# One coarse sweep with the coupling in place of two, in an oscillator, attention and FFN kernel

**Profiler page.** How to read it: one execution, slowest core, us unless ns; L and a number is a source line. 1 busy time by engine, 2 the same in 40 slices (tenths; PEclk the granted TensorE clock), 3 DMA queues, 4 the chain that set the end, 5 groups by cost and what they waited for, 6 DMA issues and landing times.

```text
span 42.2 us, 758 instructions; the slowest of 8 cores (41.8 to 42.3 us)
## 1 busy us (share of the span) xinstructions
PE 34.3 (81%) x238; PEld 23.0 (54%) x238; DVE 21.8 (52%) x94; ACT 20.1 (48%) x60; POOL 8.7 (21%) x31
## 2 busy tenths in 40 slices
PE   0699999968799986897779985898798996999510
PEld 0232774654699834762748640872484754888100
DVE  1999737888994967546624034409301044800440
ACT  0936775483699750046620740223988308960000
POOL 4688480023599400002400000000000000000000
PEclk9999999999999999999999999999999999999999
DMA  0191799899997997997960000000000000000012
GB/s 0 26 288 66 225 229 279 232 200 69 56 223 217 264 295 233 427 310 326 442 248 31 8 0 0 0 0 0 0 0 0 0 0 0 8 16 0 0 53 71
DMA packets 1908, 5.11 MB, mean 121 GB/s; under 512 B 352, under 2 KB 1008, under 8 KB 1648
## 3 DMA queue, kind: packets, MB, share of 16 engines
q1 hardware_dynamic: 1760, 5.06, 45.3%
q10 hardware_dynamic: 144, 0.01, 0.2%
HBM read 4.93 MB, written 0.13 MB: 120 GB/s over the span
## 4 chain that ended last, share of the span: by engine, by line
PE 57%; DVE 25%; issue 7%; ACT 6%; DVEq 1%
PE psum L260 11%; PE psum L371 9%; PE psum L340 5%; PE psum L276 3%; PE psum L324 2%; PE psum L286 2%; PE psum L765 2%; PE psum L317 2%; DVE dq L737 2%; PE psum L823 2%; PE psum L299 2%; PE psum L825 2%; PE psum L348 2%; PE psum L282 2%; PE psum L304 2%
## 5 line engine op out<-in xcount | busy, mean ns | idle before, releaser
L260 PE MATMUL psum<-stir 128*128 128x512 f16 x23 | 9.1, 468 | 1.5 <-DVE stir L631 1.5
L260 PEld LDWEIGHTS psum<-stir 128*128 128x128 f16 x23 | 2.7, 122 | 3.2 <-DVE stir L631 1.5
L371 PE MATMUL psum<-w_dn,hid 128*128 128x256 f32 x16 | 3.7, 384 | 0.4 <-DVE hid L477 0.4
L371 PEld LDWEIGHTS psum<-w_dn,hid 128*128 128x128 f32 x16 | 3.0, 190 | 1.0 <-issue 0.6
L340 PE MATMUL psum<-w_gu,head 128*32 128x256 f32 x32 | 1.9, 381 | 0.2 <-DVE head L467 0.2
L777 PE MATMUL psum<-wkt,wqt 128*128 128x256 f32 x8 | 2.1, 380 | 0.0
L521 POOL TENSOR_SCALAR diag<-ident 128x128 f16<-128x128 f32 x6 | 1.9, 316 | 0.5
L777 PE MATMUL psum<-wo_sb,wvt 128*128 128x256 f32 x8 | 1.9, 386 | 0.0
L480 DVE TENSOR_TENSOR y<-psum,x 128x256 f32<-128x256 f32 x1 | 0.4, 425 | 2.9 <-PE psum L371 2.9
L484 POOL TENSOR_TENSOR resid<-xt,qtok 128x256 f32<-128x256 f32 x1 | 0.7, 722 | 5.7 <-ACT qtok L388 5.7
L559 ACT ACT_TABLE_LOAD x1 | 1.3, 1283 | 1.2 <-PEq L1011 1.2
(11 more groups left out here) (207 smaller groups left out, 84.8 us busy)
## 6 DMA issues: line engine op xcount, KB each, us to landing
w_gu<-in_w_gate_up_t SPq DMA_DIRECT2D x1, 2048.0 KB, 13.4
w_dn<-in_w_down_t SPq DMA_DIRECT2D x1, 1024.0 KB, 16.8
ct<-in_coupling_t SPq DMA_DIRECT2D x1, 256.0 KB, 2.8
wqt<-in_wq_t SPq DMA_DIRECT2D x1, 256.0 KB, 2.8
wkt<-in_wk_t SPq DMA_DIRECT2D x1, 256.0 KB, 3.9
wvt<-in_wv_t SPq DMA_DIRECT2D x1, 256.0 KB, 4.7
wo_sb<-in_wo SPq DMA_DIRECT2D x1, 256.0 KB, 5.2
xf<-in_x_feat SPq DMA_DIRECT2D x1, 128.0 KB, 2.3
```

Of the source, the lines that this page charges most:

```text
L260: mm(psum[:, to, :], stir[:, 0:P], stir[:, :], start=True, stop=True)
L371: last = mm(psum[:, Y_BANK, 0:N], hid[:, at, :], w_dn[:, at, :], start=(n == 0 and j == 0), stop=(n == len(GATED_OF) - 1 and j == HALF // ...
```

**Old kernel.**

| what | value |
|---|---|
| time, median of 3 | 44.22 us (44.13 to 44.53) |
| the profiled execution: its own time | 44.22 us |
| its span, slowest core | 42.3 us (all cores 41.8 to 42.3) |
| granted TensorE clock, all cores | 1.000 |
| busy: TensorE / VectorE / ScalarE / GpSimd | 34.3 / 21.8 / 20.1 / 8.7 us |
| chain that ended last | PE 57%, DVE 25%, issue 7%, ACT 6% |

**Reference program.**

```python
def _derivative(q, p, drive, coupling, bias):
    i_couple = jnp.tanh(q) @ coupling.T
    dq = q - q ** 3 / 3.0 - p + drive + i_couple + bias
    dp = EPSILON * (q + ALPHA - BETA * p)
    return (dq, dp)
# 128 steps of RK4, DT = 0.01, q0 = p0 = cond; the trace of q is kept
x = x + attention(oscillators(cond, cond, x, coupling, bias), qkv, o_proj, gamma, beta)
x = x + ffn(attention2(x, cond, Wq, Wk, Wv, Wo), w_gate_up, w_down)
```

**Change tried.** The coarse sweep without coupling is dropped and the one left has the coupling; the first guess gets a ramp from the bias. The coupling is fetched ahead of the tokens, and the attention weights are issued when both have landed. GpSimd makes the half-precision drive `d_16`, VectorE the half-precision coupling `c_16`; before, these were VectorE's and ScalarE's. The selector `sel` is built in the tail, the diagonals are spread over GpSimd and ScalarE, the correction's products are reordered so that the first half is complete earlier, and the settled bound of the end check goes from 2^-4 to 2^-3.5.

```diff
-PASSES = 3
+PASSES = 2
-WARM = [7, 1, 1, 1, 1]
+WARM = [6, 1, 1]
-SETTLED = 2.0 ** -4
+SETTLED = 2.0 ** -3.5
...
+            if not again:
+                nc.vector.tensor_reduce(sel8[:, :], ident[:, :].rearrange("p (h t) -> p t h", t=DK), AX_X, ALU.add).then_inc(sel_done, 1)
...
         def _(sp):
+            sp.dma_start(ct[:, :, :], coupling_t).then_inc(s["ct_in"], 16)
             sp.dma_start(xf[:, :, :], x_feat).then_inc(s["xf_in"], 16)
-            sp.dma_start(ct[:, :, :], coupling_t).then_inc(s["ct_in"], 16)
+            sp.wait_ge(s["ct_in"], 16)
             sp.wait_ge(s["xf_in"], 16)
             for dst, src in ((wqt, wq_t), (wkt, wk_t)):
...
+            pool.wait_ge(s["rate_done"], 1)
+            pool.wait_ge(s["t_done"], 1)
+            for c in range(NC):
+                nc.gpsimd.tensor_scalar(ramp[:, c, :], mid_t[:, :], bias_u[:, c:c + 1], None, ALU.mult).then_inc(s["ramp_done"], 1)
+            pool.wait_ge(s["rate_done"], 2)
+            pool.wait_ge(s["xf_in"], 16)
+            for c in range(NC):
+                nc.gpsimd.tensor_scalar(d_16[:, c, :], xf[:, c, :], bias_d[:, c:c + 1], None, ALU.add).then_inc(s["d_16_done"], 1)
...
             squares(0, v0[:, :, 1:M + 1])
+            tanhs(0, v0[:, :, 1:M + 1])
             act.wait_ge(s["zeroed"], 3)
             grows(0)
-            act.wait_ge(s["ct_in"], 16)
-            nc.scalar.activation(c_16[:, :, :], ct[:, :, :], ACT.Copy, scale=SHARE).then_inc(s["c_16_done"], 1)
...
-            for c in range(NC):
-                nc.vector.tensor_scalar(d_16[:, c, :], xf[:, c, :], bias_d[:, c:c + 1], None, ALU.add).then_inc(s["d_16_done"], 1)
+            dve.wait_ge(s["ct_in"], 16)
+            nc.vector.tensor_scalar(c_16[:, :, :], ct[:, :, :], SHARE, None, ALU.mult).then_inc(s["c_16_done"], 1)
             dve.wait_ge(s["cond_done"], 1)
-            dve.wait_ge(s["guess_done"], NC)
-            nc.vector.tensor_tensor(v0[:, :, 1:M + 2], guess[:, :, :], cond_u[:, :, None].to_broadcast([P, NC, M + 1]),
-                                    ALU.mult).then_inc(s["cmid_done"], 1)
+            for c in range(NC):
+                dve.wait_ge(s["ramp_done"], c + 1)
+                dve.wait_ge(s["guess_done"], c + 1)
+                stt(out=v0[:, c, 1:M + 2], in0=guess[:, c, :], scalar=cond_u[:, c:c + 1], in1=ramp[:, c, :], op0=ALU.mult,
+                    op1=ALU.add).then_inc(s["cmid_done"], 1)
...
-            coarse_steps(0)
-            carried_p(1, cq[:, 0, :, :])
-            dve.wait_ge(s["cmid_done"], 2)
-            cubes(1, cmid[:, 0, :, :])
-            nc.vector.tensor_reduce(sel8[:, :], ident[:, :].rearrange("p (h t) -> p t h", t=DK), AX_X, ALU.add).then_inc(s["sel_done"], 1)
-            coarse_steps(1)
+            (cadd, the scan to cq and cmid of the one sweep follow here)
...
             box(0, start=True)
-            box(1, start=True)
             mm(psum[:, 4, 0:N], diag[:, EIGHTH, :], d_16[:, :, :], start=True, stop=False)
-            keep_warm(2, WARM[1])
             pe.wait_ge(s["cp_done"], 1)
             coarse_add(0, MINUS_P, cp[:, 0, :, 1:M + 1])
+            pe.wait_ge(s["c_16_done"], 1)
+            pe.wait_ge(s["cth_done"], 1)
+            for k in range(NC):
+                coarse_products(0, k, cth[:, 0, k, :])
             pe.wait_ge(s["ccub_done"], 1)
             coarse_add(0, EIGHTH, ccub[:, 0, :, :], stop=True).then_inc(s["cps_done"], 1)
...
             pe.wait_ge(s["qk_in"], 16 * 2)
             fold(7, 0, wqt, wkt)
...
+            to_token_major(0)
+            pe.wait_ge(s["th_done"], 1)
+            for m in range(NC):
+                coupled(0, m)
+            to_token_major(1)
...
+            stepped(0)
+            pe.wait_ge(s["th_done"], NC)
+            coupled(1, 0)
+            pe.wait_ge(s["m3_done"], 1)
+            slowed_and_curbed(0)
+            stepped(1)
+            coupled(1, 1)
+            slowed_and_curbed(1)
```

More of the change, by code:

```diff
@@ L64 @@
 UNIT_E = 2.0 / STEP * UNIT_F
-PASSES = 3
-MID_UNIT = [UNIT_C, 2.0 * UNIT_C, 2.0 * UNIT_C]
+PASSES = 2
+MID_UNIT = [UNIT_C, 2.0 * UNIT_C]
 KEEP_P = math.exp(-EPS_P * BETA * STEP)
@@ L139, in fhn_attention_ffn @@
         np_row, id_kept, kept, m3 = [sb(n, [P, T]) for n in ("np_row", "id_kept", "kept", "m3")]
-        bias_d, v_rate, cond_u, cond_f, p_start, decay = [
-            sb(n, [P, NC]) for n in ("bias_d", "v_rate", "cond_u", "cond_f", "p_start", "decay")]
+        bias_d, bias_u, v_rate, cond_u, cond_f, p_start, decay = [
+            sb(n, [P, NC]) for n in ("bias_d", "bias_u", "v_rate", "cond_u", "cond_f", "p_start", "decay")]
         still = sb("still", [P, NC, T])
@@ L146, in fhn_attention_ffn @@
         c_16 = sb("c_16", [P, NC, N], F16)
-        guess, v0 = sb("guess", [P, NC, M + 1]), sb("v0", [P, NC, M + 2])
-        cq = sb("cq", [P, PASSES - 1, NC, M + 2])
-        cmid = sb("cmid", [P, PASSES - 1, NC, M])
+        guess, ramp = sb("guess", [P, NC, M + 1]), sb("ramp", [P, NC, M + 1])
+        v0 = sb("v0", [P, NC, M + 2])
+        cq = sb("cq", [P, NC, M + 2])
+        cmid = sb("cmid", [P, NC, M])
         csq = sb("csq", [P, PASSES, NC, M])
@@ L156, in fhn_attention_ffn @@
         cgrow = sb("cgrow", [P, PASSES, NC, M + 2])
-        cadd = sb("cadd", [P, PASSES - 1, NC, M + 2])
+        cadd = sb("cadd", [P, NC, M + 2])
         fgrow, fadd = sb("fgrow", [P, NC, T]), sb("fadd", [P, NC, T])
@@ L219, in fhn_attention_ffn @@
                  "zeroed consts diags id_done rows_done t_done np_done kept_done m3_done sel_done "
-                 "cond_done decay_done guess_done starts_done rate_done still_done d_16_done stir_done c_16_done "
+                 "cond_done decay_done guess_done starts_done rate_done still_done d_16_done stir_done ramp_done late_diags turn_diag_done c_16_done "
                  "cmid_done csq_done cth_done cp_done ccub_done cgrow_done cps_done cadd_done cq_done "
@@ L435, in tail_dve @@
             nc.vector.tensor_scalar(km[:, :], km[:, :], NEG, None, ALU.mult).then_inc(s["km_done"], 1)
+            if not again:
+                dve.wait_ge(sel_done, 1)
+                nc.vector.tensor_copy(sel[:, :].rearrange("p (n r) -> p n r", n=TILES)[:, :, 0:DK],
+                                      sel8[:, None, :].to_broadcast([P, TILES, DK])).then_inc(sel_done, 1)
             dve.wait_ge(s["z_psum"], 1)
@@ L519, in _ @@
             pool.wait_ge(s["consts"], 1)
-            for i, times in enumerate(DIAGS):
-                nc.gpsimd.tensor_scalar(diag[:, i, :], ident[:, :], times, 0.0, ALU.mult, ALU.add).then_inc(s["diags"], 1)
+            for i in (EIGHTH, BOX, MINUS_P):
+                nc.gpsimd.tensor_scalar(diag[:, i, :], ident[:, :], DIAGS[i], 0.0, ALU.mult, ALU.add).then_inc(s["diags"], 1)
             nc.gpsimd.memset(cgrow[:, :, :, 0:2], 0.0).then_inc(s["zeroed"], 1)
-            pool.wait_ge(s["cond_done"], 2)
-            nc.gpsimd.tensor_copy(cadd[:, :, :, 0], v0[:, None, :, 0].to_broadcast([P, PASSES - 1, NC])).then_inc(s["starts_done"], 1)
-            nc.gpsimd.tensor_copy(cadd[:, :, :, 1], cond_u[:, None, :].to_broadcast([P, PASSES - 1, NC])).then_inc(s["starts_done"], 1)
             nc.gpsimd.memset(eadd[:, :, 0:2], 0.0).then_inc(s["zeroed"], 1)
             nc.gpsimd.memset(dq[:, :, :], 0.0).then_inc(s["zeroed"], 1)
+            pool.wait_ge(s["rate_done"], 1)
[6 more added lines that the diff above has]
+                nc.gpsimd.tensor_scalar(d_16[:, c, :], xf[:, c, :], bias_d[:, c:c + 1], None, ALU.add).then_inc(s["d_16_done"], 1)
+            pool.wait_ge(s["cond_done"], 2)
+            nc.gpsimd.tensor_copy(cadd[:, :, 0], v0[:, :, 0]).then_inc(s["starts_done"], 1)
+            nc.gpsimd.tensor_copy(cadd[:, :, 1], cond_u[:, :]).then_inc(s["starts_done"], 1)
             pool.wait_ge(s["cond_done"], 3)
@@ L531, in _ @@
                 nc.gpsimd.tensor_scalar(to[:, :], ident[:, :], times, 0.0, ALU.mult, ALU.add).then_inc(s["id_done"], 1)
-            nc.gpsimd.affine_select(out=causal[:, :], in_=causal[:, :], compare_op=ALU.is_ge, fill=MASKED,
-                                    base=0, pattern=[[-1, T]], channel_multiplier=1).then_inc(s["consts"], 1)
             last = PASSES - 1
-            pool.wait_ge(s["cq_done"], last)
-            nc.gpsimd.tensor_tensor(fall[:, :, :], cq[:, last - 1, :, 1:M + 1], cq[:, last - 1, :, 2:M + 2], ALU.subtract).then_inc(s["fall_done"], 1)
+            pool.wait_ge(s["ccub_done"], PASSES)
+            nc.gpsimd.tensor_tensor(fall[:, :, :], cq[:, :, 1:M + 1], cq[:, :, 2:M + 2], ALU.subtract).then_inc(s["fall_done"], 1)
             pool.wait_ge(s["fall_done"], 1)
@@ L543, in _ @@
                 nc.gpsimd.tensor_tensor(less[:, c, :], q_end[:, c, 0:T], q_end[:, c, 1:T + 1], ALU.subtract).then_inc(s["less_done"], 1)
-            pool.wait_ge(s["cth_done"], PASSES - 1)
+            pool.wait_ge(s["cth_done"], PASSES)
             nc.gpsimd.tensor_tensor(th_sq[:, :, :], cth[:, last, :, :], cth[:, last, :, :], ALU.mult).then_inc(s["th_sq_done"], 1)
@@ L547, in _ @@
```

(105 more changed lines are left out.)

**Forecast.** Up to the tokens' fine solution, one dependent chain through VectorE, ScalarE and TensorE was taken to bound the kernel, with no engine full. Sum: 44.2 - 1.8 + 0.2 - 0.3 + 0.5 = 42.8 us, range 42.1 to 43.6 us.

**Effect.** The kernel now needs 1.9% more time.

The changed kernel takes 45.26 us (median of 4, 44.87 to 45.57) against 44.21 us before: ratio 1.0193, 95% interval 1.0118 to 1.0268. It is slower by about 0.85 us by the ratio (1.05 us by the medians), where 1.4 us less was forecast. The ratios compare means without the slow executions, those over 1.5% above the fastest of the same kernel or with one die behind the other; medians and ranges are of all executions. The profiled execution took 45.34 us; core 1, one of the three with the longest span, shows 43.5 us against 42.3.

The account below looks back on a forecast made before the run.

Parts of the forecast that it names:

- Removing one coarse sweep saves 1.79 us: Coarse solution: its two middle points begin 1.79 us apart, all on the path, including 0.29 us for the selector's reduction.
- The start costs 0.2 us: Before the only sweep left: coupling first, its conversion on VectorE (0.6 us), drive later on GpSimd; charged 0.2 us.
- The new order of the correction's products saves 0.3 us: Behind the sweep: the new order of products frees the correction's first half earlier, minus 0.3 us.
- The attention weights, issued later, cost 0.5 us: Issued about 0.7 us later, key weights land near 9.2 us; their fold delays the first transposition; 0.5 us charged.
- The strongest way to the other side: At 8 to 17 us, a weights wait and fewer fillers lower TensorE's clock: 2.5 us more, about 45.3 us; slower 0.07.
- The rest of the kernel is the same chain shifted: End of the kernel: the same chain, only shifted, as its large weights had landed long before use.

**Why the prediction was wrong.**

The forecast was 42.8 us, the measured time 45.26 us, and the direction was wrong too. The main cause of the slower kernel is TensorE's pace: the drive came 2.3 us later than before (its sums began at 6.76 and not at 4.42 us), TensorE sat idle for 2.6 us between its filler products and these sums, and on five of the eight cores the products then ran at the 1.2 GHz pace (0.43 us for a 512-column product and not 0.21) until about 10 to 12 us; on two more they reached full pace and fell back at about 8.5 us. With six more filler products in that gap and nothing else changed the kernel took 43.96 us, ratio 0.996 to the kernel before and not 1.019. The reverse holds as well: the kernel before with five fillers fewer at the start was 1.1% slower. The second cause is that two GpSimd steps in series make the drive late, 0.8 us. Point by point:

- *Removing one coarse sweep saves 1.79 us.* Right as a mechanism and in size. With the tokens fetched first, drive and ramp on VectorE and eight fillers, the middle point that feeds the fine sweep began 1.72 us earlier than before on the same core (6.62 and not 8.34 us), and four cores of the fastest execution had spans of 40.6 or 40.7 us against 42.2 usual before. As a whole that kernel didn't gain (median 44.68 us): a late coupling or late weights held up other cores.
- *The start costs 0.2 us.* This step failed, and it is the term that cost the forecast its gain. The middle point that feeds the fine sweep began at 8.29 us and not at 8.43, so the start gave back 1.65 of 1.79 us. Three pieces in series made most of it: the small inputs landed at 4.11 and not at about 3.4 us, since 256 KB of coupling now left ahead of the tokens (with twelve fillers, putting the tokens first again brought them from 3.75 to 4.05 us back to 3.05 to 3.7 us); GpSimd took 1.03 us for a ramp of 33 columns per half; and then 1.20 us for the drive, for which VectorE took 0.58 us before. From the drive's sums to the middle point it then took 1.53 us at the low pace, against 1.37 us on a core at full pace. The forecast priced the coupling's conversion, took the small inputs as unmoved and gave the ramp no price. With ramp and drive both on VectorE and ten fillers the time was 43.41 us, ratio 0.978 against 0.996 with fillers and GpSimd: 0.8 us for the two GpSimd steps.
- *The new order of the correction's products saves 0.3 us.* Wrong. From the start of the fine sweep's sum to the second scan of the correction it took 14.73 - 9.76 = 4.97 us before, and 14.29 - 9.25 = 5.04 us after on a core at full pace (14.42 - 9.38 = 5.04 with the twelve fillers). The products that were moved forward wait 0.18 us for the tanh. The sum of the first half comes 0.2 us earlier behind the fine sweep's sum (3.71 and not 3.92 us), that of the second half, which ends the chain, no earlier (4.72 and not 4.68 us).
- *The attention weights, issued later, cost 0.5 us.* Wrong here: they were issued 1.2 us later and not 0.7, but landed 4.3 us after their issue and not 5.2, at 9.05 us, and TensorE reached them at 10.5. Where the start is earlier the wait appears on some cores: 0.2 us with ten fillers and both steps on VectorE, 0.8 us with twelve fillers and the tokens fetched first, 1.4 us with eight fillers, the tokens first and both steps on VectorE.
- *The strongest way to the other side.* It named the right mechanism, TensorE at the lower clock, with 45.3 us, but at 7% and for the wrong reason: a wait for the weights behind 8 us; the forecast's own sum had no term for it. The idle stretch was the one ahead of the first sums. That its time meets the measured one is luck: it put 2.5 us on the clock, which cost about 1.0 us, and the rest was the late start. A forecast that had followed the drive's lateness would have seen that one filler fewer and a later drive open a gap where before the fillers ended at 4.63 us, with the sums ready.
- *The rest of the kernel is the same chain shifted.* Right: the second scan of the correction starts 1.22 us later (15.95 against 14.73), and the last instruction of the chain 1.24 us later (42.04 against 40.80).

In sum, by the ratios, the gap between forecast (42.8 us, 0.968) and result (1.019) is 2.3 us: about 1.0 us pace and 0.8 us GpSimd. The rest, some 0.5 us, wasn't separated. The later small inputs (0.7 us at the start of the chain), the reordering that brought nothing (0.3 us) and, in the kernel with ten fillers, the fillers that hold TensorE until 5.9 us with the drive ready at 5.2 are the candidates, argued and not shown alone. That the pace cost may itself vary by core is seen in one execution of the changed kernel, where core 6 kept to 41.9 us with a drive only 0.2 us earlier than that of core 1, whose span was 43.5 us.

**What to carry to other kernels.**

When a step near the start is moved to another engine or behind another transfer, follow its time to the first product that needs it, and then look at what TensorE does meanwhile: idle time there can be paid twice, once as a delay and once as products at half pace. Fillers mend the second, but too many of them are a delay of their own: ten or twelve at the low pace lasted until 5.9 to 6.7 us on several cores, past a drive that was ready at 5.2 or 5.5 us. Price every new small instruction by a row of the same engine and kind; a ramp of 33 columns can cost more than a conversion of 512. On eight cores the slowest counts, so a gap that disturbs only some cores sets the time.

**What was unexpected of the hardware.**

- The granted clock of the profile can read 1.00 while products run at 1.2 GHz: between 9.0 and 10.5 us core 1 showed 1.00 and core 4 showed 0.50, and both took 1.91 us for the fold that takes 1.03 us at 2.4 GHz (core 1's began at 10.5 us, and its clock still read 1.00 there). It is so in the kernel before as well: the clock row is full from the start, while the seven fillers there took 3.17 us, 0.45 us each. The mean of 1.000 for all its cores doesn't mean that they ran at 2.4 GHz from the start.
- With the drive on VectorE and six fillers, an idle stretch of 0.51 us went with the low pace at 7.1 us on one core, and one of 0.67 us with the full pace at 6.8 us on another. The length of the gap alone doesn't tell what a core gets.
- GpSimd needs 1.03 us for the two ramp instructions where a conversion of 128x512 runs on VectorE beside them. With the tokens fetched first and twelve fillers it needed 0.73 us on the four cores of one execution on which that conversion came later, and 0.89 to 0.99 us on the four on which it overlapped. VectorE needs 0.41 us for the same two. The Trainium skill, "GPSIMD Engine Reference", section "8. Key points", says that GpSimd shares its SBUF interfaces with VectorE and contends with VectorE instructions in a 2-port perf mode or with two SBUF inputs; the 0.3 us agrees, though no run changed only that. The drive, a pair of 128x128 instructions, took 1.19 us on GpSimd even where VectorE was idle beside it, and 0.5 us on VectorE.
- 8 KB issued at 0.73 us landed at about 4.1 us on core 1 with 256 KB issued at the same time in another queue, and at about 3.4 us with 128 KB there.
